# Routing set between the first shared tiles of a mixture of experts, and half of the shared tiles behind the experts

## What was changed

The order of the tiles becomes 8 shared, 20 expert, 8 shared. The slots, the one-hot tables and the token list are computed between the first tiles, and so are the Fourier weights' product on TensorE and the split of its result. The gathers of the expert rows start with the third pair of tiles. ScalarE turns the rows and rounds the hidden values of the first eight tiles and takes every expert output. Four of the eight weight pieces move to steps 4 to 7 of the first block of the third stage. The first four gathers of the expert outputs stand ahead of the last pair's scales, and the first block's sums stand in the last steps of the tile loop.

```diff
-    LATE = NT - TP
-    SEQ = [("shared", t) for t in range(LATE)] + [("expert", t) for t in range(ST)] + [("shared", t) for t in range(LATE, NT)]
+    FRONT = NT // 2
+    SEQ = [("shared", t) for t in range(FRONT)] + [("expert", t) for t in range(ST)] + [("shared", t) for t in range(FRONT, NT)]
...
-    PIECES = {AT["expert", 2 * n + 7]: n for n in range(6)}
-    PIECES.update({AT["expert", ST - 1] + 7 + n: 6 + n for n in range(2)})
-    GATHERS = (5, 3, 2, 2, 2, 1, 1, 1, 1, 2)
-    SCALES = {3: 0, 5: 1, 8: 2, 11: 3}
+    PIECES = {AT["expert", 2 * n + 9]: n for n in range(4)}
+    GATHERS = {2: 5, 3: 3, 4: 3, 5: 2, 6: 2, 7: 2, 8: 2, 9: 1}
+    SCALES = {3: 0, 5: 1, 7: 2, 10: 3}
...
     def on_act(g):
         kind, t = SEQ[g]
-        return kind == "expert" and t % 2 == 1
+        return kind == "expert"
...
 # SyncE, loads of the second mixture's weights
+                if first and b == 1:
+                    for m in (2, 3):
+                        for k in range(2):
+                            if m == 2:
+                                sp.wait_ge(q.tsp, 3 + k)
+                            else:
+                                sp.wait_ge(q.s_lo, 5 + k)
+                            sp.dma_start(raw[k][:, :], a["sw"][m, k]).then_inc(s_in[k], 16)
...
 # TensorE, tile loop
             if g < G:
                 gate_up(g)
+            if g == 0:
+                fourier_weights()
+            if g == 1:
+                counts()
+                fourier_product()
+            if g in (2, 3):
+                places(g - 2)
+            if g == 4:
+                pe.wait_ge(q.ml, 1)
...
 # ScalarE, tile loop
+        def rows_turned(g):
+            act.wait_ge(q.q_tp, g + 1)
+            need(act, q.gu, g - 2)
+            cp(q_t[:, g % 3, :, :].rearrange("p k c -> p (k c)"), bank_b[QT][:, 0:D]).then_inc(q.q_tc, 1)
...
+        def hidden_round(g):
+            act.wait_ge(q.mch, 8 * (g // 2) + 7)
+            fn(hf[:, g % NB, :], hf[:, g % NB, :], ACT.Identity, scale=mst[:, 7, g % NB:g % NB + 1], bias=RND).then_inc(q.hr_a, 1)
+
         for g in range(G + 6):
             if g < G:
                 silu(g)
+            if g == 0:
+                fourier_weights()
+            if g + 2 < FRONT:
+                rows_turned(g + 2)
+            if g == 2:
+                fourier_product()
...
+            if 0 <= g - 3 < FRONT:
+                hidden_round(g - 3)
...
 # ScalarE and VectorE, first block of mix
+                if not prev and 4 <= st < 8:
+                    if st == 4:
+                        for k in range(TE):
+                            act.wait_ge(y_out[k], 16 * (E // 2))
+                    s_high(st // 2, st % 2)
...
+                if not prev and 4 <= st < 8:
+                    s_low(st // 2, st % 2)
...
 # VectorE, tile loop
         for g in range(G + 6):
-            if 4 <= g < 4 + WC:
-                w_tern(E, 0, g - 4)
-            if g + 2 < G:
+            if FRONT <= g + 2 < G:
                 rows_turned(g + 2)
             if 0 <= g - 6 < G and not on_act(g - 6):
                 out_of(g - 6)
             if g < G:
                 hidden(g)
-            if 0 <= g - 3 < G:
+            if FRONT <= g - 3 < G:
                 hidden_round(g - 3)
+            if g == 0:
+                slots_of(0)
+                slots_of(1)
+            if g in (1, 2):
+                one_hots(g - 1)
+            if g == 3:
+                fourier_low()
+                tokens_of_slots()
+            if 4 <= g < 4 + WC:
+                w_tern(E, 0, g - 4)
             if g in PIECES:
                 s_low(PIECES[g] // 2, PIECES[g] % 2)
+            if 0 <= g - G - 2 < TP:
+                combine(0, g - G - 2)
...
 # GpSimd
-        hold(q.inv_ok, 1)
-        hold(q.rows_ok, 1)
-        for k in range(G // 2):
-            if k < len(GATHERS):
-                gather(sum(GATHERS[:k]), GATHERS[k])
+        for k in range(CHAINS - 1):
+            if k == 1:
+                expert_scales()
+            if k in GATHERS:
+                if k == 2:
+                    hold(q.inv_ok, 1)
+                    hold(q.rows_ok, 1)
+                gather(sum(n for c, n in GATHERS.items() if c < k), GATHERS[k])
             if k in SCALES:
                 tile_scales(SCALES[k])
             hidden_scales(k)
...
         hold(q.y_ok, LAST_Y)
         for k in range(TE):
             hold(y_out[k], 16 * (E // 2))
-        gather_rows(0)
+        gather_places(0)
+        gather_rows(0, TP)
+        hidden_scales(CHAINS - 1)
+        gather_rows(TP, 2 * TP)
         hold(q.g1_in, 48)
         add_bias(0)
```

More of the change, by code:

```diff
@@ L232, in _program @@
         route r_sub r_exp cnt_rd r_ps r_inv oh_ok oh_used built2 tsc rows_ok q_tp q_tc gu msg silu hmul hsq hmax
-        mch hr h_tp h_tc dn y_ok s_hi s_lo gix comb xb rows_in xt_ps x4h x4l hp inv_ok h4h h4l l2d ne_a
+        mch hr_a hr_d h_tp h_tc dn y_ok s_hi s_lo gix comb xb rows_in xt_ps x4h x4l hp inv_ok h4h h4l l2d ne_a
         ne_d thi tsp g1_ps gh_ok gt_ok g2_ps gch gexp e_g1 e_hid e_g2 e_gl e_exp e_mix e_rs e_zh e_zl e_f e_o pool_held sync_held zh zl f_ps f_ok o_out g1_in""".split()
@@ L269, in _program @@
     UP = 2 * R + D
-    LATE = NT - TP
-    SEQ = [("shared", t) for t in range(LATE)] + [("expert", t) for t in range(ST)] + [("shared", t) for t in range(LATE, NT)]
+    FRONT = NT // 2
+    SEQ = [("shared", t) for t in range(FRONT)] + [("expert", t) for t in range(ST)] + [("shared", t) for t in range(FRONT, NT)]
     G = len(SEQ)
     AT = {tile: g for g, tile in enumerate(SEQ)}
-    PIECES = {AT["expert", 2 * n + 7]: n for n in range(6)}
-    PIECES.update({AT["expert", ST - 1] + 7 + n: 6 + n for n in range(2)})
-    GATHERS = (5, 3, 2, 2, 2, 1, 1, 1, 1, 2)
-    SCALES = {3: 0, 5: 1, 8: 2, 11: 3}
+    PIECES = {AT["expert", 2 * n + 9]: n for n in range(4)}
+    GATHERS = {2: 5, 3: 3, 4: 3, 5: 2, 6: 2, 7: 2, 8: 2, 9: 1}
+    SCALES = {3: 0, 5: 1, 7: 2, 10: 3}
     LAST_Y = AT["expert", ST - 1] + 1
+    CHAINS = G // 2
     def is_split(g):
@@ L413, in _ @@
             y_store(t)
-            for n in range(6):
-                if t == 2 * n + 1:
+            for n in range(2):
+                if t == 2 * n + 3:
                     s_load(n // 2 + 1, n % 2)
@@ L422, in types @@
         def types(p):
+            first = isinstance(p, int) and p == 0
             for b in range(2):
+                if first and b == 1:
[6 more added lines that the diff above has]
+                            sp.dma_start(raw[k][:, :], a["sw"][m, k]).then_inc(s_in[k], 16)
                 sp.sem_inc(q.sync_held, 1)
@@ L427, in types @@
                     c = 4 * b + m
-                    if c >= 2:
+                    if first and c in (0, 1):
+                        sp.wait_ge(q.s_lo, 3 + c)
+                    elif first and c in (4, 5):
+                        sp.wait_ge(q.s_lo, 3 + c)
+                    elif c >= 2:
                         need(sp, q.tsp, 8 * p + c - 1)
-                    elif isinstance(p, int) and p == 0:
-                        sp.wait_ge(q.s_lo, 7 + c)
                     else:
@@ L589, in _, with fourier_weights @@
                 router(NP - 1, j - 1)
[L592 to L595, removed]
+        def fourier_weights():
+            pe.wait_ge(q.m_in, 48)
+            for o in range(KD):
+                for out_bank, terms in ((HT, ((fr, 0), (fi, 1))), (DN, ((fi, 0), (fr, 2)))):
+                    seq = [(w, t, k) for w, t in terms for k in range(KD)]
+                    for n, (w, t, k) in enumerate(seq):
+                        last = mm(bank[out_bank][:, o * D:(o + 1) * D], w[:, k, o * P:(o + 1) * P], dft[:, t, k, :],
+                                  start=n == 0, stop=n == len(seq) - 1)
+            last.then_inc(q.m1, 1)
@@ L596, in _, with fourier_product @@
+        def fourier_product():
+            pe.wait_ge(q.m1e, 2)
+            for m in range(KD):
+                seq = [(w, t, k) for w, t in ((a_re, 0), (a_im, 2)) for k in range(KD)]
                 for n, (w, t, k) in enumerate(seq):
-                    last = mm(bank[out_bank][:, o * D:(o + 1) * D], w[:, k, o * P:(o + 1) * P], dft[:, t, k, :],
+                    last = mm(bank[HT][:, m * D:(m + 1) * D], w[:, k, m * P:(m + 1) * P], dft[:, t, k, :],
                               start=n == 0, stop=n == len(seq) - 1)
-        last.then_inc(q.m1, 1)
@@ L600, in _ @@
[L600 to L613, removed]
@@ L614, in _, with counts, places @@
-        last.then_inc(q.m2, 1)
-        pe.wait_ge(q.cnt_rd, 1)
-        for k in range(2):
+            last.then_inc(q.m2, 1)
+        def counts():
+            pe.wait_ge(q.r_ps, 1)
+            pe.wait_ge(q.w_rec, E + 1)
+            sel = sel_b[:, :, :].rearrange("p t e -> p (t e)")
+            mm(bank[RB][:, 0:NT * E], triu[:, :], sel, start=True, stop=True)
+            mm(bank[RB][:, NT * E:2 * NT * E], ones[:, :], sel, start=True, stop=True).then_inc(q.r_inv, 1)
+        def places(k):
```

(118 more changed lines are left out.)

## The program it belongs to

```python
def bitlinear(x, w):
    xn = rmsnorm(x, BIT_EPS)
    xq = xn + stop_gradient(activation_quant(xn) - xn)
    wq = w + stop_gradient(weight_quant(w) - w)
    return xq @ wq.T
def bit_mlp(x, gate_proj_w, down_proj_w):
    gate, y = split(bitlinear(x, gate_proj_w), 2, axis=-1)
    return bitlinear(silu(gate) * y, down_proj_w)
...
shared_out = bit_mlp(x_flat, shared_gate_w, shared_down_w)
router_probs = softmax((rmsnorm(x_flat, RMS_EPS) * gate_norm_w) @ gate_w.T)
top_k_weights, top_k_indices = top_k(router_probs, 2)
for e in range(8):
    sel = expert_mask[:, e] > 0
    keep = sel & (cumsum(sel) <= capacity)
    routed = routed + where(keep, w_e, 0)[:, None] * bit_mlp(x_flat, expert_gate_w[e], expert_down_w[e])
...
# second mixture: s0, s1 = dense(x, swi[0], swo[0]), dense(x, swi[1], swo[1]); eo by the type of the row
x = x + attn(cond(x))
x = x + fourier(cond2(x))
```

## The kernel as it stood

| what | value |
|---|---|
| time, median of 3 runs | 622.31 us (622.02 to 624.54) |
| the profiled execution's own time | 622.16 us |
| its span | 620.4 us |
| busy: PE, DVE, ACT, POOL | 87%, 64%, 46%, 27% of the span |
| mean granted clock of TensorE | 0.959 |
| chain that ended last, by engine | PE 69%, DVE 10%, POOL 9%, issue 6%, ACT 2% |

### Its profile

One profiled execution on the slowest core, in us unless ns is written; L12 is line 12 of the kernel. 1 busy time (PEld: TensorE's weight loads), 2 busy tenths in 40 slices (PEclk: granted clock), 3 DMA queues, 4 the chain that ended last, 5 costly groups with the idle time before them and its releaser, 6 DMA issues.

```text
span 620.4 us, 10208 instructions
## 1 busy us (share of the span) xinstructions
PE 540.7 (87%) x3285; PEld 456.7 (74%) x3294; DVE 400.0 (64%) x786; ACT 287.0 (46%) x600; POOL 169.3 (27%) x315
## 2 busy tenths in 40 slices
PE   0898999997836688876599999999999999999995
PEld 0797989886732355554388899888998889988895
DVE  1788897975687999997554544565346653566335
ACT  2546465564414477987243334342343513424232
POOL 2504224140406888656650024000230001000000
PEclk9999999999697899999599999899999999999998
DMA  7663553435060101543451303321243220222101
GB/s 223 207 202 100 159 172 123 144 119 186 20 202 22 26 19 37 156 149 97 155 171 61 107 1 98 108 68 35 73 99 100 68 70 31 69 68 69 35 1 34
DMA packets 28156, 60.25 MB, mean 97 GB/s; under 512 B 4626, under 2 KB 15252, under 8 KB 27988
## 3 DMA queue, kind: packets, MB, share of 16 engines
q1 hardware_dynamic: 25252, 52.07, 26.6%
q0 software_dynamic: 2176, 5.52, 3.6%
q10 hardware_dynamic: 688, 2.16, 1.0%
HBM read 53.96 MB, written 5.78 MB: 96 GB/s over the span
## 4 chain that ended last, share of the span: by engine, by line
PE 69%; DVE 10%; POOL 9%; issue 6%; ACT 2%; SPq 1%; DMA 1%; DVEq 0%; ACTq 0%; POOLq 0%
PE bank L745 22%; PE bank L719 14%; PE bank L551 8%; PE bank L726 7%; PE bank L523 6%; POOL xg L1790 3%; PE bank L772 1%; SPq L319 1%; POOL mst L1815 1%; POOL gat L1848 1%; PE bank L496 1%; PE bank L755 1%; PE bank L715 1%; POOL mst L1821 1%; PE bank L473 1%
## 5 line engine op out<-in xcount | busy, mean ns | idle before, releaser
L1606 DVE SCALAR_TENSOR_TENSOR ring_lo<-bank,ring_hi 128x512 fp32r<-128x512 f32 (+1 forms) x128 | 71.2, 557 | 108.5 <-ACT ring_hi L1114 108.4
L1114 ACT ACTIVATE ring_hi<-bank 128x512 fp32r<-128x512 f32 (+1 forms) x128 | 62.8, 492 | 142.1 <-PE bank L719 74.0
L745 PE MATMUL bank<-ring_hi,sw 128*128 128x512 f32 x256 | 90.6, 394 | 0.3 <-issue 0.3
L719 PE MATMUL bank<-x_hi,sw 128*128 128x512 f32 x240 | 86.4, 404 | 0.0
L745 PEld LDWEIGHTS bank<-ring_hi,sw 128*128 128x128 f32 x256 | 48.5, 190 | 12.2 <-issue 1.1
L1553 DVE TENSOR_TENSOR tw_lo<-raw,tw_hi 128x1024 fp32r<-128x1024 f32 x32 | 39.1, 1223 | 22.8 <-ACT tw_hi L1091 22.8
L719 PEld LDWEIGHTS bank<-x_hi,sw 128*128 128x128 f32 x240 | 46.0, 192 | 10.6
L1853 POOL TENSOR_TENSOR xs<-gat,bias_b 128x1024 f32<-128x1024 f32 (+1 forms) x4 | 9.6, 2394 | 157.2 <-DVE gat L1488 157.2
L745 PE MATMUL bank<-ring_lo,sw 128*128 128x512 f32 x128 | 50.7, 396 | 0.0
L719 PE MATMUL bank<-x_lo,sw 128*128 128x512 f32 x120 | 48.2, 402 | 0.0
L1091 ACT CAST tw_hi<-raw 128x1024 fp32r<-128x1024 f32 x32 | 33.6, 1049 | 27.4 <-DMA raw<-in_wo 27.3
(11 more groups left out here) (289 smaller groups left out, 1443.9 us busy)
## 6 DMA issues: line engine op xcount, KB each, us to landing
raw<-in_wi SPq DMA_DIRECT2D x16, 512.0 KB, 3.7
raw<-in_wo SPq DMA_DIRECT2D x16, 512.0 KB, 4.3
w_raw<-in_gT SPq DMA_DIRECT2D x10, 512.0 KB, 4.4
w_odd<-in_gT SPq DMA_DIRECT2D x8, 512.0 KB, 4.7
raw<-in_sw SPq DMA_DIRECT2D x8, 512.0 KB, 3.9
b_raw<-in_b SPq DMA_DIRECT2D x7, 384.0 KB, 3.9
w_raw<-in_dT SPq DMA_DIRECT2D x5, 512.0 KB, 3.4
y_d<-ys SPq DMA_DIRECT2D x20, 128.0 KB, 1.7
```

The source lines that it names most:

```text
L719: last = mm(out[:, :], w[:, k, fs], x[:, k, :], start=m == 0, stop=m == len(seq) - 1)
L745: last = mm(out, w[:, f, ms], x[:, columns(st)], start=opens and t == 0, stop=f == KF - 1 and t == 2, skip_group_check=True)
L1114: fn(ring[st % 3][0][:, c], bank[HB[st % 3]][:, c], ACT.Relu).then_inc(q.h4h, 1)
L1606: stt(lo[:, c], bank[HB[st % 3]][:, c], 0.0, hi[:, c].bitcast(F32), ALU.max, ALU.subtract).then_inc(q.h4l, 1)
```

## Forecast, written ahead of the run

The prediction took VectorE's routing, then GpSimd, later VectorE, and at the end the gathers of expert outputs to bound the expert stage. Its terms +1, -2, -5 and +1 sum to -5 us: 617 us, range 609 to 624.

## Timing with the edit

New time over old: 1.0109, so slower.

The changed kernel takes 628.23 us (median of 7 runs, 626.05 to 633.49) against 622.31 us before: the ratio is 1.0109, with a 95% interval of 1.0078 to 1.0140 (the two medians alone give 1.0095). It is slower by about 1%, clear of the noise.

A forecast was written before the change was run, and what follows sets the result against it.

The forecast's parts named there:

- The early start: Front of expert stage: tiles start near 178 us, gathers some 9 us later, GpSimd gives back 7 to 8; about +1 us.
- one pace-setter: Expert stage after the token list: GpSimd sets the pace, a pair with two gathers every 5.83 us before the change.
- The later tiles: Later tiles: VectorE loses two weight pieces and every expert output, ScalarE gains outputs and becomes the limit; about -2 us.
- The end: Before the first mixing block: four of eight output gathers run before the last pair's scales, the rest right behind; -5 us.
- The weight pieces in the mixing block: First mixing block: four weight pieces move in, one load after another must land in two buffers; about +1 us.
- The way to the other side: Later gathers starve the experts and weight pieces stall the first mixing block: 628 us; chance of slower 0.14.

## Review

### Why the prediction was wrong

**The main cause.** The kernel became slower by 5.9 us (628.23 against 622.31 us) since the tenth pair of tiles is done 10.6 us later (its scales end at 262.1 instead of 251.5 us), which is more than the 5.4 us that the change wins behind it up to the mixing block. Three things in the order of the engines' programs share the 10.6 us. Routing between the tiles delays the first gather of expert rows by 16.4 us (207.3 instead of 190.9 us). ScalarE's rounding of the first eight tiles stands ahead of the squares on which GpSimd's next scales wait. And the experts come four tiles sooner. With routing put back ahead of the tiles and the rounding back on VectorE, the tenth pair ended at 255.2 us and the kernel took 625.02 us, even with the kernel before (ratio 1.0030, 0.9994 to 1.0066). With the order of 12, 20 and 4 tiles put back too, the tenth pair ended at 251.3 us, so the three together are the whole 10.6 us (one run, 623.81 us: the gain at the end of the tiles was gone then; counted from the first gather, some 1 us may lie elsewhere).

TensorE's lower clock is not the cause by itself. Its mean granted clock fell from 0.959 to 0.945, but with routing alone put back ahead of the tiles it was 0.959 again, and the kernel still took 626.05 us.

In the prediction's terms, the sum of +1, -2, -5 and +1 us was measured as +10.6, -2.0, -3.4 and +0.9 us.

**The early start, which the prediction put at about +1 us: wrong, it cost 10.6 us.** This is the step that failed. It said that the token list would come at 195 us and the first gather near 200 us, 9 us late, and that GpSimd, with two pairs fewer to do beside the gathers, would give 7 to 8 us of it back.

- The list came at 198.3 us and the gather at 207.3 us, 16.4 us late. VectorE stood 4.59 us for the counts, two products of 0.22 us which TensorE did behind the Fourier weights' products; the prediction did not read that order. And the scales of the first pair, which all others follow, began only at 194.4 us: the square that they need stood in ScalarE's program behind a wait of 8.38 us for the turned rows of a later tile, which in TensorE's program stood behind products that waited 8.27 us for VectorE's one-hot table.
- From the first gather to the tenth pair's end GpSimd took 54.8 us for eight pairs instead of 60.6 us for ten: 5.8 us given back, not 7 to 8. The prediction's 3.5 to 4 us for a pair were too many: in the trace before, a pair's scales keep GpSimd for 3.3 us, from 211.25 us to the next pair's gather at 214.53 us.
- Above all the picture of one pace-setter was too simple. With routing alone put back ahead of the tiles (626.05 us), the first gather came 16.2 us sooner and the mixing block only 2.0 us; with five gathers moved one pair forward, the kernel became slower still (633.53 us), since the pair's scales moved back. With rounding on ScalarE, the pairs went in a loop of scales, rounding, square and next scales: with routing ahead, the pairs from the second to the fifth were 7.0 to 8.4 us apart instead of 5.8 to 6.0 us in the kernel before. Of the 5.3 us that these three steps lost, giving the rounding back to VectorE as well took back 2.5 us. The prediction left the move of the rounding out of its sum, and did not ask what stands behind it on ScalarE.
- It did not see either that experts four tiles sooner make their gathers and the products of their rows' scales fall due sooner on GpSimd. With routing ahead and the rounding on VectorE, the tenth pair ended at 255.2 us with eight shared tiles ahead and at 251.3 us with twelve (251.5 us in the kernel before), so the order was worth up to 3.9 us there. Moving GpSimd's small product of scales one pair forward took back 1.7 us of it (621.12 us).

**The later tiles, put at -2 us: right in size, -2.0 us.** But that ScalarE, with all expert outputs, would become the limit there made no difference that could be measured: with every second output given back to VectorE (628.55 us) the mixing block started at 313.3 instead of 313.4 us. The gain may lie in the weight pieces that VectorE and ScalarE no longer do there; that was not tested by itself.

**The end, put at -5 us: right in kind, -3.4 us.** From the seventeenth pair's scales to the mixing block it takes 17.2 instead of 20.6 us. Four gathers do run ahead of the last pair's scales, but the other four wait behind these from 301.6 to 304.9 us.

**The weight pieces in the mixing block, put at +1 us: +0.9 us in the profiled executions.** But that stretch took 311.8 to 314.0 us in eight runs that all move these pieces (312.2 us before), so a cost of this size is not shown. A stall of several us is not there.

**The way to the other side** (late gathers that starve the experts, and a stalled first block, 628 us) had the right time, in part by luck: of its two halves the late gathers were a part of the cause, and the stall did not come.

**What stays open.** The three parts of the 10.6 us cannot be given one number each, because two of them hide one another in part: putting back routing alone and rounding alone brought 1.4 and 1.1 us at the fifth pair, both together 4.8 us; at the mixing block it was 2.0, 0.2 and 5.8 us, but there the gathers were dealt otherwise. And with routing ahead, the rounding on VectorE and GpSimd's product of scales one pair sooner, the block starts 2.4 us sooner than in the kernel before (305.8 against 308.2 us), while the times are even (0.9958 to 1.0027); the profiled execution of that run, 619.30 us, was the fastest of its ten (median 621.12 us).

### What to carry to other kernels

When an operation moves to another engine, look at what stands behind it in that engine's program, and not at its duration alone: a rounding of 0.8 us that waits for another engine's result holds back every later operation there, and if one of them feeds that other engine, the two form a loop whose length is the sum of all steps in it. When work moves between the steps of a pipeline, each engine's small parts of it (two products of 0.22 us, one product of scales of 0.21 us) have to be placed by when their readers need them, not next to the large part they belong to. And where two delays lie side by side, undoing one shows little; undo both before calling either harmless.

### What the runs showed of the hardware

A small operation of GpSimd was stretched to the end of a long one of VectorE. After, from the timeline:

```profile
194.10 2.29 DVE L1467 TENSOR_TENSOR oh_p<-iota_p,c 128x2048 f16<-128x2048 f32 x1
...
194.43 2.01 POOL L1882 TENSOR_SCALAR mst<-mst 128x2 f32<-128x2 f32 x1 [31.87 <-ACT m_junk L1053]
```

The operation on two columns takes 0.19 us elsewhere (213.86 us); here 2.01 us, and it ends at 196.44 us, 0.05 us behind VectorE's one-hot table, which began 0.33 us before it. So the table set between the tiles also held up the scales of a tile, here by 1.8 us. The Trainium skill, SBUF — State Buffer, section "SBUF: two separate sides", says that a VectorE operation with two inputs in SBUF and a GpSimd operation that reads SBUF lock each other out of a port pair that they share, for a whole instruction; the trace agrees, with 2.01 us against 0.19 us.

TensorE's clock was lower at the front of the tiles, too. In the stretch in which it stood 5.33 us for the first expert rows (columns as in the heading):

```profile
core 0: us, PE busy (x) PEld busy (x) DVE busy (x) ACT busy (x) POOL busy (x), PEclk, DMA share, GB/s
...
210.00:220.00 10.00, 4.67 (x21) 2.82 (x20) 3.39 (x7) 2.93 (x7) 7.74 (x15) 0.50 0.14 33
220.00:230.00 10.00, 7.58 (x51) 4.49 (x50) 7.01 (x17) 7.67 (x16) 6.48 (x13) 0.99 0.11 29
```

The granted clock was at the lower of its two levels, 0.50 (1.2 of 2.4 GHz), for the whole of 210 to 220 us, in which it was busy 4.67 of 10 us, and at 0.99 in the next 10 us; in the kernel before it was 1.00 from 210 to 220 us. A tile's four gate and up products took 1.91 us at 216.33 us and 1.02 us at 222.15 us. What this cost the time as a whole was not measured.
